# A four-layer graph network: where the first masked block, the early row splits and the first scan chunk's halves are placed

## What was changed

1. `between_groups`: masking and counting of block 0's first chunks are issued between the groups of the first layernorm. VectorE masks chunk g-1 after it has split group g (g from 1 to 4); ScalarE makes the block's labels after group 0 and counts chunk g-2 after group g (g from 2 to 4).
2. `first_bits`: the masked stage's SyncE program ends with the loads of block 0's bits, into a buffer that lives through both stages. VectorE ends the masked stage with the split of the first two groups of rows (`EARLY = 2`); mamba's layernorm splits the other three.
3. The first chunk's SiLU, softplus logarithm, step size and first B product are done half by half, with the SiLU table loaded before the first half; the first decay is issued before the last step of the front. TensorE's fill of aggregation matmuls for block 1 follows its own table.
4. `artanh_series`: in the hyperbolic chain the power series is computed before the wait for ScalarE's logarithms.

```diff
@@ layernorm.on_vector
+                if after_group:
+                    after_group(g)
@@ layernorm_last.on_vector
+        dve.sem_inc(high_ready, EARLY)
+        dve.sem_inc(halves_ready, EARLY)
...
-        split(0)
+        split(EARLY)
...
-        for g in range(1, T // GT):
+        for g in range(EARLY + 1, T // GT):
@@ aggregate_masked, sync, after its loop
+            for k in range(RING):
+                sp.wait_ge(bits_out[k], 16 * (NCH // RING + 1))
+            for k in range(4):
+                sp.dma_start(first_bits[:, k, :].bitcast(BF16),
+                             m.adj8[0, :, k * QT * W // 2:(k + 1) * QT * W // 2]).then_inc(first_bits_in[k], 16)
@@ aggregate_masked, scalar (label_block, count_chunk and low_halves are the parts of the old body)
+            def between_groups(g):
+                if g == 0:
+                    act.wait_ge(y16_ready, 2)
+                    label_block(0)
+                if g >= 2:
+                    count_chunk(0, g - 2)
+            norm_on_scalar(act, between_groups)
             act.wait_ge(n_made, 1)
-            body(0, False)
+            for k in range(T // GT - 2, NCH):
+                count_chunk(0, k)
+            low_halves(0)
@@ aggregate_masked, vector (mask_chunk and finish_block are the parts of the old loop)
+            def between_groups(g):
+                if g >= 1:
+                    mask_chunk(0, g - 1)
+            norm_on_vector(dve, labels_in_16_bits, between_groups)
+            for k in range(T // GT - 1, NCH):
+                mask_chunk(0, k)
+            finish_block(0)
...
+            dve.wait_ge(n_done, NB - 1)
+            dve.wait_ge(masked_used, NB * NPAIR + 4)
+            for g in range(EARLY):
+                at = slice(g * GT, (g + 1) * GT)
+                dve.tensor_copy(m.hh[:, at, 0:D], m.agg[:, at, :]).then_inc(split_step, 1)
+                dve.wait_ge(split_step, 2 * g + 1)
+                dve.tensor_tensor(m.hh[:, at, D:2 * D], m.agg[:, at, :], m.hh[:, at, 0:D], ALU.subtract).then_inc(split_step, 1)
+            dve.wait_ge(split_step, 2 * EARLY)
@@ hyperbolic_chain.on_vector: the series leaves artanh and is called before each wait
+        artanh_series(norm[:, OF_X])
         dve.wait_ge(for_dve, 6)
         artanh(norm[:, OF_X], S("at_x"))
...
+        artanh_series(S("n_h"))
         dve.wait_ge(for_dve, 11)
         artanh(S("n_h"), S("at_h"))
@@ mamba, sync
-            for g in range(2):
-                for k in range(4):
-                    bits_load(g, k)
+            for k in range(4):
+                bits_load(1, k)
@@ mamba, gpsimd
+            def first_step_size():
+                for h in range(2):
+                    pool.wait_ge(first_ln, h + 1)
+                    pool.tensor_tensor(dts[:, 0, h, :], dts[:, 0, h, :], soft[:, h, :], ALU.add).then_inc(first_dt, 1)
+                    pool.wait_ge(first_dt, 2 * h + 1)
+                    pool.tensor_tensor(dtu[:, h, :], dts[:, 0, h, :], us[:, 0, h, :], ALU.mult).then_inc(first_dt, 1)
+                pool.wait_ge(first_dt, 4)
+                pool.sem_inc(dt_ready, 2)
+                pool.wait_ge(bbc_in[0], 16)
+                for h in range(2):
+                    pool.tensor_tensor(bx[:, 0, h, :], dtu[:, h, :], bbc[:, 0, 0, :], ALU.mult).then_inc(first_dt, 1)
+                pool.wait_ge(first_dt, 6)
+                pool.sem_inc(bx_ready, 1)
@@ mamba, scalar
+            def first_half_silu():
+                act.wait_ge(misc_free, use(0, U0) + 1)
+                act.preload_act_table_set("silu_and_others")
+                act.activation(us[:, 0, 0, :], us[:, 0, 0, :], ACT.Silu).then_inc(first_silu, 1)
+            def second_half_silu():
+                act.wait_ge(misc_free, use(0, U1) + 1)
+                act.activation(us[:, 0, 1, :], us[:, 0, 1, :], ACT.Silu).then_inc(first_silu, 1)
+                act.wait_ge(first_silu, 2)
+                act.sem_inc(u_ready, 1)
...
-                if h == 1:
+                if isinstance(f, int) and f == 0:
+                    act.wait_ge(soft_step, 2 * h + 2)
+                    act.activation(soft[:, h, :], soft[:, h, :], ACT.Ln, bias=1.0).then_inc(first_ln, 1)
...
             for u in range(UN):
+                if u == 30:
+                    act.wait_ge(first_dt, 1)
+                    decay_of(0, 0, 0)
                 front_step(0, 0, u)
@@ mamba, vector: the first scan of half h
+                    if isinstance(c, int) and c == 0 and n == 0:
+                        dve.wait_ge(first_dt, 5 + h)
@@ mamba, tensor
             FILL = (2, 18, 8, 4, 0, 0, 0, 6, 2, 4, 8, 4, 12, 8, 4, 0)
+            FIRST_FILL = (2, 18, 8, 4, 0, 4, 0, 6, 12, 4, 8, 4, 4, 4, 2, 0)
```

More of the change, by code:

```diff
@@ L143, in layernorm, with on_vector @@
         sem(s) for s in ("step", "ln_done", "var_ready", "y0_ready", "shift_ready", "h_ready", "high_ready", "halves_ready"))
-    def on_vector(dve, between=None):
+    def on_vector(dve, between=None, after_group=None):
         for t in range(T):
@@ L252, in _, with aggregate_masked @@
             on_scalar(act)
-def aggregate_masked(nc, m, a, x_in):
+def aggregate_masked(nc, m, a, x_in, first_bits, first_bits_in):
     KC = CH * W
@@ L281, in aggregate_masked @@
         n_rstd, n_shift, n_eps = sb("n_rstd", [P, BT], FP32), sb("n_shift", [P, BT], FP32), sb("n_eps", [P, 1], FP32)
-        n_step, n_root, n_made = sem("n_step"), sem("n_root"), sem("n_made")
+        n_step, n_root, n_made, n_done = sem("n_step"), sem("n_root"), sem("n_made"), sem("n_done")
+        split_step = sem("split_step")
         h0_in, r_step, x_step = sem("h0_in"), sem("r_step"), sem("x_step")
@@ L307, in _ @@
             act.sem_inc(counted, RING)
-            norm_on_scalar(act)
-            act.wait_ge(y16_ready, 2)
             N_STEPS = 4
@@ L342, in normalise_step, with label_block @@
                     for t in range(BT):
-                        act.activation(m.agg[:, bass.ds(ib * BT + (t - BT), 1), :].rearrange("p a d -> p (a d)"), at(t), ACT.Relu,
-                                       scale=n_rstd[:, t:t + 1], bias=n_shift[:, t:t + 1])
-            def body(ib, back):
+                        last = act.activation(m.agg[:, bass.ds(ib * BT + (t - BT), 1), :].rearrange("p a d -> p (a d)"), at(t), ACT.Relu,
+                                              scale=n_rstd[:, t:t + 1], bias=n_shift[:, t:t + 1])
+                    last.then_inc(n_done, 1)
+            def label_block(ib):
                 act.wait_ge(pair_ready, ib * NPAIR + 1)
@@ L350, in body, with count_chunk, low_halves @@
                                    ACT.Copy).then_inc(yb_ready, 1)
[L351 to L361, removed]
+            def count_chunk(ib, k):
+                act.wait_ge(adj_in[k % RING], (ib * (NCH // RING) + k // RING + 1) * 16)
+                act.wait_ge(counted, ib * NCH + (RING + k - 1))
+                act.activation(junk[:, k % 2, :], adj[:, k % RING, :].bitcast(U32), ACT.Sign,
+                               accum_out=m.nz[:, bass.ds(ib * NCH + k, 1)]).then_inc(counted, 1)
+                act.wait_ge(bits_ready, ib * NCH + (RING + k + 1))
+                act.dma_start(m.adj8[bass.ds(ib, 1), :, k * KC // 2:(k + 1) * KC // 2].rearrange("b p n -> (b p) n"),
+                              bits[:, k % RING, :].bitcast(BF16)).then_inc(bits_out[k % RING], 16)
+            def low_halves(ib):
                 act.wait_ge(masked_used, ib * NPAIR + (NPAIR + 4))
@@ L364, in body @@
                     act.activation(low[:, b, :, :], m.acc[b][:, :, D:2 * D], ACT.Copy).then_inc(low_ready, 1)
+            def between_groups(g):
[5 more added lines that the diff above has]
+            norm_on_scalar(act, between_groups)
             act.wait_ge(n_made, 1)
-            body(0, False)
+            for k in range(T // GT - 2, NCH):
+                count_chunk(0, k)
+            low_halves(0)
             with act.Fori(0, NB - 1) as rest:
-                body(rest + 1, True)
+                ib = rest + 1
+                label_block(ib)
+                for k in range(NCH):
+                    normalise_step(ib, k)
+                    count_chunk(ib, k)
+                low_halves(ib)
         @block.vector
@@ L381, in labels_in_16_bits @@
                 dve.tensor_copy(y16[s * G32:s * G32 + CLS, :], yt[s * G32:s * G32 + CLS, :]).then_inc(y16_ready, 1)
[L383 to L389, removed]
-                    dve.nop(nofuse=True)
[L391 to L402, removed]
@@ new lines, in mask_chunk @@
+            def mask_chunk(ib, k):
+                r = k % RING
+                dve.wait_ge(adj_in[r], (ib * (NCH // RING) + k // RING + 1) * 16)
+                dve.wait_ge(bits_out[r], (ib * (NCH // RING) + k // RING + 1) * 16)
+                dve.nop(nofuse=True)
+                dve.tensor_scalar(bits[:, r, :], adj[:, r, :], 1.0, None, ALU.is_equal,
+                                  saturate=False).then_inc(bits_ready, 1)
```

(92 more changed lines are left out.)

## The computation

```python
def _layernorm(x): return (x - mean(x)) / sqrt(var(x) + 1e-5)      # per row of 128

def masked(input, A, h0, y):            # layer 0; A is 5000 x 5000 of 0 and 1
    adj = A * (y @ y.T)                 # keep edges between rows of one label
    adj = adj / maximum(sum(abs(adj), axis=1), 1e-12)
    return 0.9 * (adj @ input) + 0.1 * h0

def mamba_layer(x, adj, ...):           # layer 1; adj is the unmasked A
    h = relu(adj @ x @ gcn_w + gcn_b)
    h = (h - mean) * rsqrt(var + 1e-5) * ln_g + ln_b
    xz = h @ w_in;  xc, z = xz[:, :256], xz[:, 256:]
    u = silu(conv4(xc) + conv_b)
    dbc = u @ w_xp
    dt = softplus(dbc[:, :8] @ w_dt + b_dt);  B, C = dbc[:, 8:24], dbc[:, 24:]
    state[t] = exp(dt[t] * A) * state[t-1] + dt[t] * B[t] * u[t]     # the scan over rows
    return ((state @ C + u * D_skip) * silu(z)) @ w_out

h = relu(_layernorm(x)); x = x + masked(h, adj, h0, y)
h = relu(_layernorm(x)); x = x + mamba_layer(h, adj, ...)
h = relu(_layernorm(x)); x = x + hyperbolic_layer(h, adj, weight, bias)   # artanh, tanh of row norms
h = relu(_layernorm(x)); x = x + sensitive_layer(h, adj, W, B)            # adds nothing where adj is 0 or 1
```

## Baseline

| | |
|---|---|
| median of three runs | 1390.66 us (1390.34 to 1390.69) |
| profiled execution, its own time | 1391.41 us |
| its span in the profile | 1389.3 us |
| busy share of the span: TensorE, VectorE, ScalarE, GpSimd | 79%, 76%, 60%, 45% |
| masked stage, first 8-bit chunk to the last gather | 47.27 to about 460.7 us |
| first scan of mamba | 531.07 us |
| hyperbolic layer's first step | 1163.56 us |

### Its profile

How to read it: one execution, slowest core, us unless ns; L and a number is a source line. 1 busy time by engine, 2 the same in 40 slices (tenths; PEclk the granted TensorE clock), 3 DMA queues, 4 the chain that set the end, 5 groups by cost and what they waited for, 6 DMA issues and landing times. The chain is left out here.

```text
span 1389.3 us, 21821 instructions
## 1 busy us (share of the span) xinstructions
PE 1091.0 (79%) x7014; PEld 727.3 (52%) x7064; DVE 1061.9 (76%) x1399; ACT 831.5 (60%) x1583; POOL 629.7 (45%) x428
## 2 busy tenths in 40 slices
PE   0466677666677688999999999999978572699995
PEld 0233444333443334565665666566655562588884
DVE  7888898888898506999998989899897974633333
ACT  2766677666677135766776777676776632533333
POOL 3012112112112108998988989898897940000000
PEclk9998998998998899999999999999997785799998
DMA  9588898888897316435353443525322204255551
GB/s 277 212 308 313 338 341 307 307 321 312 336 338 266 129 51 227 131 107 173 96 169 114 147 134 111 173 78 175 106 78 93 76 16 161 61 165 164 166 166 35
DMA packets 66931, 252.84 MB, mean 182 GB/s; under 512 B 8392, under 2 KB 9168, under 8 KB 54032
## 3 DMA queue, kind: packets, MB, share of 16 engines
q1 hardware_dynamic: 49584, 220.56, 46.8%
q10 hardware_dynamic: 17280, 31.46, 6.0%
HBM read 219.88 MB, written 32.11 MB: 181 GB/s over the span
## 5 line engine op out<-in xcount | busy, mean ns | idle before, releaser
L1448 DVE TENSOR_TENSOR_SCAN agg<-ps,state_fast,bx_fast 128x512 f32<-128x512 f32 x320 | 391.5, 1266 | 73.9 <-ACT ps L1380 37.2
L1154 POOL TENSOR_TENSOR bx_fast<-dtu_fast,bbc_fast 128x1024 f32<-128x1024 f32 x160 | 374.0, 2367 | 24.2 <-DVE agg L1448 11.9
L1380 ACT ACTIVATE ps<-dts_fast,decay_fast 128x512 f32<-128x512 f32 x320 | 217.9, 686 | 104.1 <-DVE agg L1448 96.9
L400 DVE TENSOR_TENSOR masked<-bits,ps 128x1024 bf16<-128x1024 fp8e4 x200 | 235.6, 1218 | 24.1 <-DVE bits L391 20.4
L438 PE MATMUL ps<-h_halves,masked 128*128 128x257 f16 x1600 | 232.1, 292 | 11.0 <-DVE masked L400 10.3
L357 ACT ACTIVATE sign_out<-adj 128x2048 bf16<-128x2048 uint32 x100 | 190.2, 1902 | 37.3 <-DVE bits L391 30.3
L777 PE MATMUL ps<-h_halves,bits_l 128*128 128x257 f16 x1600 | 178.7, 275 | 33.5 <-DVE h_halves L668 33.5
L426 PE MATMUL ps<-y_block,yt 16*128 16x512 bf16 x400 | 82.5, 417 | 154.6 <-DVE masked L400 90.3
L1626 PE MATMUL ps<-bits_fast,h_halves 128*128 128x512 fp8e4 x800 | 194.3, 385 | 11.3 <-DMA bits_fast<-adj_compact 10.8
L438 PEld LDWEIGHTS ps<-h_halves,masked 128*128 128x128 bf16 x1600 | 148.3, 103 | 87.1 <-issue 42.7
L777 PEld LDWEIGHTS ps<-h_halves,bits_l 128*128 128x128 fp8e4 x1600 | 156.8, 98 | 55.4 <-DVE h_halves L668 33.8
(11 more groups left out here) (289 smaller groups left out, 1246.6 us busy)
## 6 DMA issues: line engine op xcount, KB each, us to landing
adj<-in_adj SPq DMA_DIRECT2D x100, 1024.0 KB, 6.8
bbc_fast<-b_rows SPq DMA_DIRECT2D x80, 512.0 KB, 4.4
adj_compact<-bits ACTq DMA_DIRECT2D x100, 256.0 KB, 5.3
bits_fast<-adj_compact SPq DMA_DIRECT2D x40, 640.0 KB, 4.5
bits_l<-adj_compact SPq DMA_DIRECT2D x40, 640.0 KB, 4.0
cbc_fast<-b_rows SPq DMA_DIRECT2D x40, 256.0 KB, 4.8
x_cur<-in_x SPq DMA_DIRECT2D x5, 512.0 KB, 5.8
h_block<-in_L_gnn_h SPq DMA_DIRECT2D x10, 256.0 KB, 5.2
```

Source lines behind the costliest of these rows:

```text
L400: dve.tensor_tensor(masked[:, q % 4, :, :], bits[:, r, j * 2 * W:(j + 1) * 2 * W].rearrange("p (s n) -> p s n", s=2), m.acc[2 + q % 2][:, ...
L1154: pool.tensor_tensor(bx[:, n % LAG, :, :], dtu[:, :, :], bbc[:, n // 2 % 4, n % 2, :].unsqueeze(1).to_broadcast([P, 2, W]), ALU.mult).then ...
L1380: act.activation(da[u % 3], dts[:, q, h, :], ACT.Exp, scale=decay[:, h * ST + n:h * ST + n + 1]).then_inc(a_ready, 1)
L1448: dve.tensor_tensor_scan(hs[:, n % LAG, h, :], da[u % 3], bx[:, n % LAG, h, :], state[:, u:u + 1], ALU.mult, ALU.add).then_inc(scan_done, 1)
```

## On the chip

Run time stayed within half a per cent, down by 0.49%.

The changed kernel took 1384.93 us, the median of seven runs (1382.56 to 1385.73), against 1390.66 us. The ratio is 0.9951, with a 95% interval from 0.994 to 0.9962: 5.3 to 8.3 us less. The profiled execution took 1385.07 us, with a span of 1382.9 us.

What follows compares the result with a forecast made beforehand. In four places the engine setting the pace of what follows sits idle, so savings there should move everything behind. Layernorm 2.5, change of stage 4.2, first chunk 2.9 and hyperbolic chain 0.9 sum to 10.5 us: 1380.2 us, between 1375.5 and 1385.5.

Steps and rivals of the forecast that it cites:

- Layernorm: First layernorm: four masked chunks fill VectorE's waits for ScalarE, so the fifth chunk starts near 59.7 us, not 62.21: 2.5 us.
- Change of stage: Masked stage's end: early bits and two early splits let TensorE start just behind the barrier, near 467.3 us: 4.2 us.
- The one wait: First layernorm: ScalarE's labels (1.27 us) ahead of group 1 lengthen one VectorE wait from 1.12 to about 2.4 us.
- two groups split in VectorE's idle time (3.9 us beside GpSimd's 3.9): End of masked stage: VectorE's two early splits take 3.9 us while idle, beside GpSimd's 3.9 us.
- First chunk: Start of the scan: work half by half; second state's product, ready 3.0 us earlier, sets VectorE's gain: 2.9 us.
- Hyperbolic chain: Hyperbolic chain: two waits of 0.47 us vanish, 0.9 us.
- The way to a slower time: Longer masked prologue: TensorE at low clock, adjacency ring stalled by early loads, scan lead lost to ScalarE's decays: about 1394 us.
- one of its signs: Masked prologue: its greater length keeps TensorE at the low clock, part of the route to about 1394 us.

## Review

### Why the prediction was right, and where it was too large

The prediction was faster by 10.5 us, to 1380.2 us, between 1375.5 and 1385.5. The kernel took 1384.93 us, a gain of 5.7 us. The direction was right and each of the four places gained something, but the time lies only 0.6 us inside the range, because one term of the sum was nearly empty; that the layernorm gained 1.5 us more than foretold was luck that helped to keep it inside.

Main cause of the outcome: of the four parts three paid. In the profiled executions the new order of block 0 (masking between the layernorm's groups, outside the loop) brought 4.05 us, the first chunk done by halves 2.6 us, and the series computed ahead of its wait 0.9 us. The change of stage, foretold as the largest term, brought 1.4 us up to TensorE's start, and TensorE's low clock took 1.5 us behind it. With the change of stage alone put back, the time stayed where it was: 1384.35 us against 1384.93.

- Layernorm, foretold 2.5 us from VectorE's waits for ScalarE: the fifth chunk started 3.2 us earlier and block 0 ended 4.05 us earlier. The mechanism was right, the term too small. The one wait grew to 2.42 us, as foretold, but four splits and four chunks then took 21.95 us (37.06 to 59.01), where the prediction added up 22.64 from the pace in the loop; the chunks behind them gained another 0.85 us. With the masking alone put behind the layernorm again, block 0 ended 3.40 us later than in the changed kernel; that run had a wait of 0.68 us of its own, so the interleaving is worth some 2.7 to 3.4 us and the place outside the loop, which the prediction didn't price, 0.65 to 1.3. In the whole time that run cost 1.5 us by the medians (1386.47 us), 2.7 us by the spans.
- Change of stage, foretold 4.2 us: the step that failed is "two groups split in VectorE's idle time (3.9 us beside GpSimd's 3.9)". VectorE was idle, but the two engines did not run at their own speeds side by side. VectorE's four operations stretched to 6.5 us (458.66 to 465.20), GpSimd's three from 3.7 us (the prediction's 3.9) to 5.3, so the barrier opened near 465.7 us though the last reciprocal was done at 458.4. With one group split early instead of two, GpSimd's third operation fell from 1.52 back to 1.26 us, TensorE began 1.5 us earlier behind the reciprocal, and the kernel took 1382.64 us. With no group split early and the bits fetched behind the barrier, GpSimd's three took 1.04, 1.26 and 1.26 us. The Trainium skill, "SBUF — State Buffer", section "Who interferes with whom", says that GpSimd and VectorE share a pair of ports as an exclusive lock: a VectorE instruction with two inputs in SBUF contends with a GpSimd instruction that reads SBUF, one in a two-port mode (which casts can enter) contends too, and the later one waits for the whole instruction of the other. The taking of turns in the trace agrees: GpSimd's operation of 1.26 us took 2.24 us and ended 1.13 us behind VectorE's subtraction, VectorE's cast of 0.69 us took 1.75 us and ended 0.55 us behind that operation. No run shows the ports themselves.
- The clock: the prediction counted TensorE's earlier start in full and took the aggregation's 18.85 us as fixed. It was 20.37 us, with the granted clock at 0.50 of 2.4 GHz (1.2 GHz) in its first 6 us, where the kernel before has a mean of 0.75. With extra matmuls that kept TensorE at work through the wait, the aggregation took 17.43 us at a granted clock of 1.00 and the kernel took 1383.13 us. How much of the lost 1.5 us is the change's doing stays open: with the first chunk done whole again, a program that is the same up to there and has the same wait of 9.40 us, the aggregation took 19.12 us. Whether the kernel before gets the shorter low stretch by chance or by rule is not shown either, since there is one profiled execution of it.
- First chunk, foretold 2.9 us: 2.6 us up to the third state's scan. With the first chunk done whole again the same stretch took 2.58 us more and the kernel 1387.95 us. The first scan itself gained 3.9 us on the first projection, but the second state waited 1.18 us for GpSimd, as foretold. The lead did last through the scan stage: 625.4 us from there to the hyperbolic chain before, 625.7 after.
- Hyperbolic chain, foretold 0.9 us from two waits: 0.90 us in the trace. No run put this part back alone.
- The way to a slower time that the prediction named did not come about, though one of its signs did: TensorE's granted clock stood at 0.50 from 55 to 60 us, but VectorE masked its chunks there without a wait, and the rest of the masked stage took 374.78 us against 374.83.

The gains of the four parts add up to about 8.9 us. In the profiled pair the first aggregation (1.5 us), the scan stage (0.3) and the last gathers (0.7) took 2.5 us of that and left 6.4 us; the medians' 5.7 us lies within the interval of 5.3 to 8.3. The last gathers' share is the clock as well: their matmuls took 179.30 us after and 178.65 before, with a granted clock of 0.52 and 0.63 in the first six microseconds. All the change does there is shorten TensorE's wait ahead of them (33.54 to 32.62 us). In one profiled execution each of the changed kernel and five variants of it these matmuls took 179.10 to 179.30 us, so the loss comes back; that the kernel before always takes 178.65 is not shown.

### What to carry to other kernels

An idle engine is a free slot only if the engine that works beside it keeps its own speed. Here one early split and the early bits gained 2.8 us up to TensorE's start, two early splits only 1.3. Before VectorE work is put beside GpSimd's last operations ahead of a barrier, look in the trace for a place where the two already overlap, and price the pair by that. Work moved into waits for another engine (ScalarE's groups here) paid more than its waits, because the block also left its loop. When a wait of TensorE becomes shorter but stays (7.9 to 10.8 us in these runs), the matmuls behind it can still begin at the low clock, as they did in each run without the extra matmuls, so a gain ahead of them should be read at their end.

### What the runs showed of the hardware that had not been expected

VectorE's fp32 to fp16 cast of 128x1024 took 0.69 us alone and 1.75 us where it was issued beside a running GpSimd tensor_tensor of 128x512; its subtraction 1.23 us alone and 1.94 and 2.17 us beside one. GpSimd's operations of 1.04 and 1.26 us took 1.42 and 2.24 us.

The same aggregation of 80 matmuls behind a wait of 8 to 11 us took 18.85, 19.12, 19.43, 19.73, 20.15 and 20.37 us in profiled executions of six programs, and 17.43 us where TensorE had worked through the wait. The Trainium skill, "TensorE: Matmul & The Clock Gate", section "What's actually happening", says that the number of slow matmuls at a start varies from run to run; these durations agree.

A block taken out of its loop ran its chunks at 3.62 us each on VectorE (59.01, 62.63 and 66.25 us) where the loop ran them at 3.71 us.
